# Shared expert of the last four tiles moved behind the decoder loop

## The chip, the cores and the metric

The kernel runs on one core of one Trainium2 chip. The metric is device time in microseconds (us) of one execution. PE is TensorE (PEld its weight loads), DVE is VectorE, ACT is ScalarE, POOL is GpSimd, SP is SyncE, which in this kernel issues most DMAs (SPq is its queue).

## The reference

A decoder layer on 4096 tokens of width 256, three layer norms, no mask between batches but a causal one in the first attention. The first attention runs over the 16 heads of a single token; the second is a cross attention with int8-rounded input and output; the last part is a mixture of 16 experts plus one shared expert.

```python
x = _layernorm(x + _L0_attn_ref(x, Wqkv, bqkv, Wout, bout), axis=-1)
x = _layernorm(x + _L0_xattn_ref(x, ctx_2048, wq, bq, wkv, bkv, wp, bp), axis=-1)
x = _layernorm(x + _L0_ffn_ref(x, Wg, W1, W3, W2, Ws1, Ws3, Ws2), axis=-1)
...
scores = jax.nn.softmax(xt @ Wg.T, axis=-1)          # router: top 2 of 4 groups, top 4 of 16 experts
h = jax.nn.silu(jnp.einsum('td,eid->eti', xt, W1)) * jnp.einsum('td,eid->eti', xt, W3)
expert_out = jnp.einsum('eti,edi->etd', h, W2)
y = jnp.einsum('etd,te->td', expert_out, combine)
z = jax.nn.silu(xt @ Ws1.T) * (xt @ Ws3.T) @ Ws2.T   # the shared expert, hidden width 352
return (y + z).reshape(B, S, D)
```

## The kernel before

All instructions are written out by hand, engine by engine; waits on semaphores set the order between engines, the order in the code sets it within an engine. There are three stages.

**The decoder loop** handles 32 tiles of 128 tokens, one new tile in each of 37 steps. It is a software pipeline: in step i tile i-1 (called `a_`) does its self attention, tile i-2 (`b`) its cross query and scores, tile i-3 (`c`) its cross mix, projection and second norm, tile i-4 (`d`) its router and the up half of the shared expert, tile i-5 (`e`) the down half of the shared expert, its ranks and its positions. Steps 32 to 36 drain the pipeline: no new tile comes in, and fewer tiles are left in each step.

The shared expert of a tile on its way: `shared_up` on PE (L589, eight matmuls into `ps_b`, later four into `ps_a`; each fp32 matmul is two rows or more in the trace), `shared_silu` on ACT (L792, with a load of the Silu table, after which L811 loads the Exp table again in the next step), `shared_gate` on DVE (L1331 and L1335, into the one buffer `sh_hidden`), `shared_down` on PE (L598, into `ps_a`), `shared_out` on DVE (L1342, into `base`), and a store of `base` to `sum_rows0` on SP (L417). On PE `emit` puts `shared_down(e)` between the transposes at the head of a step and the cross query product, and `shared_up(d)` between the cross scores and the attention transposes (L589).

The router of a tile on its way: `x2` comes from ACT (L847, after POOL's `rsqrt`), is transposed on PE (L565), copied to `x2_t` on ACT (L748), multiplied with `wg_t` on PE (L571, the logits), then come `neg_max`, the exponentials on ACT (L825), some fifteen small DVE instructions up to `member` (L1323), `ranks` on PE (L581) and `positions` on DVE (L1351 to L1365). POOL's `scatter` (L980) writes the tile's rows to `sorted_rows` at these positions, with four indirect DMAs; in a step it stands ahead of the `rsqrt` of tile `c`.

**Between the stages** DVE turns the counts of all tiles into a table: `tail` (L1419), then eleven small instructions and `entry_wide` (L1435), a transpose of it on PE (`entries_to_rows`, L671), and `eid` and `row_start`. SP waits for `tail`, and in 16 turns reads a number from it (L424) and issues a DMA that writes zero rows behind each expert's rows (L425). Only then does it load the first four blocks of sorted rows (`expert_rows`, L438 and L439).

**The expert stage** runs over 144 blocks of 128 sorted rows: transpose (L680), up (L710), silu, gate, transpose (L688), down (L719) and, on POOL, an indirect DMA that adds into `sum_rows` (L1024). Before its first block PE waits for the shared expert of the last tile. At the end the two sums are added, normed and stored.

Of the kernel before, what the change touches and what calls it, by code (L numbers as in the profile page):

```python
# [21 lines left out]
P = 128  # L22
TOKENS, DIM = 4096, 256
# [65 lines left out]
def decoder(nc, a, out):  # L89
    with ExitStack() as ctx:  # L90
# [172 lines left out]
        bias_part = prod[0:1, 0, 0:3 * BIASES // 2].bitcast(BF16).rearrange("p (k n) -> p k n", k=3)  # L263
        entry_wide = c_prob[:, 0:4 * P].rearrange("p (w c n) -> p w c n", w=2, c=2)
        row_in = k_blk[:, 1].rearrange("p k h m -> p (k h m)")[:, 0:RING * ROW].rearrange("p (s d) -> p s d", d=ROW)
        down = spare[:, 0:RING * DIM].rearrange("p (s d) -> p s d", d=DIM)
# [16 lines left out]
        ps_b = ps("ps_b", 512)  # L283


        diagonal = QUADS * (4 * HEADS + 4)
# [43 lines left out]
        def live(i, lag):  # L330

            return i is None or 0 <= i - lag < TILES

        def products(t, r):
# [26 lines left out]
        def _(sp):  # L361
# [28 lines left out]
            def emit(t, i):  # L390
                if live(i, -2):
                    load_tile(t.later(2))

                if i in (2, 4):
                    sp.dma_start(w13[:, i // 2 - 1], a["w13"][:, i // 2 - 1]).then_inc(S["experts_in"], 16)
                elif i == 5:
                    sp.dma_start(w2[:], a["w2"]).then_inc(S["experts_in"], 16)
                elif i == 1:
                    sp.dma_start(ws13[:], a["ws13"]).then_inc(S["shared_in"], 16)
                    for lo, hi in WS2_PIECES:  # L400
                        j, k = lo // HALF, lo // P
# [12 lines left out]
                if live(i, 5):  # L414
                    e = t.later(-5)
                    sp.wait_ge(S["sh_down_sb"], e.n + 1)
                    sp.dma_start(sum_dram[0][bass.ds(e.n * P + SPARE_ROWS, P), :], base[:, e.slot]).then_inc(base_stored[e.slot], 16)  # L417
# [23 lines left out]
            for i in range(RING):  # L441
                expert_rows(0, i)
            sp.wait_ge(S["tails_in"], 16 * (EXPERTS - FIRST_TAILS))
            with sp.Fori(1, PAIR_TILES // RING) as turn:
# [18 lines left out]
        def _(pe):  # L463
# [119 lines left out]

            def shared_up(bank, columns, t):

                for w in range(2):
                    for j, (at, width) in enumerate(columns):
                        for k in range(KC):
                            last = mm(bank[0:width, (w * len(columns) + j) * P:(w * len(columns) + j + 1) * P],  # L589
                                      ws13[:, k, w * SHARED + at:w * SHARED + at + width], x2_t[:, k],  # L590
                                      start=(k == 0), stop=(k == KC - 1))
                last.then_inc(S["sh_up_mm"], 1)

            def shared_down(t):
# [4 lines left out]
                last.then_inc(S["sh_down_mm"], 1)  # L599

            def emit(t, i):
                a_, b, c, d, e = (t.later(-k) for k in range(1, 6))
# [4 lines left out]
                if live(i, 2):  # L607
                    free(pe, S["sh_hidden"], 2 * b.n - 5)
                    transposed(ps_b, x_round, S["xint_ready"], S["xint_t_mm"], b)
                if live(i, 4):  # L610
                    transposed(ps_c, x2[:, d.ring], S["x2_ready"], S["x2_t_mm"], d)
                if live(i, 5):
                    shared_down(e)
# [6 lines left out]
                if live(i, 4):  # L620
                    product(ps_c, EXPERTS, x2_t, wg_t, S["x2_t_sb"], S["logit_mm"], d)
                if live(i, 3):
# [11 lines left out]
                if i == 4:  # L634
                    pe.wait_ge(S["shared_in"], 16 * (1 + len(WS2_PIECES)))
                if live(i, 4):
                    if i is None or i <= TILES:
                        alone(pe, S["vsum_sb"], d.n + 4, S["pe_waited"])
                    shared_up(ps_b, ((0, P), (P, P)), d)
# [14 lines left out]
                if live(i, 3):  # L654
                    product(ps_c, DIM, oint_t, wp_t, S["oint_t_sb"], S["proj_mm"], c)
                if live(i, 4):
# [38 lines left out]
            def expert_step(turn, c, i, e_before):  # L695
# [17 lines left out]
                if i is None or i >= 1:  # L713
                    if e_before is None:
                        e_before = expert_of(n - 1)
                    pe.wait_ge(S["ex_h_t_sb"], n)
                    free(pe, S["ex_down_sb"], n - 1)
                    for j in range(2):
# [4 lines left out]

            pe.wait_ge(S["sh_hidden"], 2 * TILES)
            entries_to_rows()
            pe.wait_ge(S["pos_ready"], TILES)
            pe.wait_ge(S["experts_in"], 48)
            pe.wait_ge(S["eid_ready"], 1)
            pe.wait_ge(S["sh_down_sb"], TILES)
            transpose_rows(0, 0, 0)  # L730
# [13 lines left out]
        def _(act):  # L744
# [53 lines left out]
            def emit(t, i):  # L798
# [3 lines left out]
                if live(i, 4):  # L802
                    free(act, S["sh_up_mm"], 2 * d.n)
                    out_of(flat(x2_t), ps_c[:, 0:DIM], S["x2_t_mm"], S["x2_t_sb"], d)
# [5 lines left out]
                if live(i, 4):  # L810
                    activate(exp_set[:], minus_one[:], ACT.Exp)  # L811
# [23 lines left out]
                if live(i, 1):  # L835
                    keys_out(a_, 1, range(ROW_HEADS)).then_inc(S["kv_sb"], 1)
                if live(i, 4):
                    shared_silu(ps_b, sh_gate[:, 0:2 * P], 2 * P, P, 2 * d.n)
# [9 lines left out]

            steps(emit)


# [202 lines left out]
        def _(dve):  # L1054
# [271 lines left out]

            def shared_gate(t):

                dve.wait_ge(S["sh_silu"], 2 * t.n + 1)
                free(dve, S["sh_down_mm"], t.n)  # L1330
                v.tensor_tensor(sh_hidden[:, 0:2].rearrange("p j n -> p (j n)"), sh_gate[:, 0:2 * P], ps_b[:, 2 * P:4 * P],  # L1331
                                ALU.mult).then_inc(S["sh_hidden"], 1)
                rows = SHARED_PARTS[2]
                dve.wait_ge(S["sh_silu"], 2 * t.n + 2)
                v.tensor_tensor(sh_hidden[0:rows, 2], sh_gate[0:rows, 2 * P:], ps_a[0:rows, P:2 * P], ALU.mult)\  # L1335
                    .then_inc(S["sh_hidden"], 1)

            def shared_out(t):

                dve.wait_ge(S["sh_down_mm"], t.n + 1)  # L1340
                free(dve, base_stored[t.slot], t.turn * 16)
                v.tensor_tensor(base[:, t.slot], ps_a[:, 0:DIM], x2[:, t.ring, 0:DIM], ALU.add).then_inc(S["sh_down_sb"], 1)  # L1342

            def positions(t, i):
# [23 lines left out]
            def emit(t, i):  # L1368
# [12 lines left out]
                def self_out_then_gate(t):  # L1381
                    yield from self_out(t)
                    if live(i, 4):
                        shared_gate(d)
                        yield
# [11 lines left out]
                those((cross_query, b, 2), (lambda t: positions(t, i), e, 5), (router_max, d, 4))  # L1397
                if live(i, 5):
                    shared_out(e)
# [3 lines left out]
                those((cross_softmax, b, 2), (router, d, 4), (self_out_then_gate, a_, 1), (cross_out, c, 3))  # L1403
                if live(i, 4) and not live(i, 1):
                    shared_gate(d)

# [33 lines left out]
            v.tensor_copy(row_start[:], ps_b[0:1, 2 * P:2 * P + PAIR_TILES]).then_inc(S["starts_ready"], 1)  # L1440


            def gate(pre, n, c, width, other):
# [124 lines left out]
```

## Time and profile before

| | us |
|---|---|
| median of 3 runs | 1084.5 (1082.24 to 1087.4) |
| the profiled execution | 1084.26 |
| its span in the trace | 1082.4 |
| decoder loop, up to the end of the last `base` | about 638 |
| from there to the first block of sorted rows in place | 638 to 659.8 |
| expert stage on PE | 659.9 to 1032 |
| final sums, norms and stores | 1032 to 1082.4 |

PE is busy 84% of the span, DVE 71%, POOL 62%, ACT 49%. The 40 slices of the page show PE at 9 tenths nearly throughout, with a dip in the slices from about 600 to 660 us, where its clock also shows 6 tenths. 1.9 us of the execution lie outside the span.

### The profile page before, as it was taken

How to read it: one execution, taken by the hardware profiler on the slowest of the kernel's cores; microseconds unless marked ns; L12 is line 12 of the kernel's file. 1: busy time of each engine (PE TensorE's matmuls, PEld its weight loads, DVE VectorE, ACT ScalarE, POOL GpSimd, SP SyncE). 2: the span in 40 equal slices, each digit the busy share in tenths (PEclk: the TensorE clock that was granted, in tenths of full speed). 3: DMA queues.
4: the chain of work that ended last, by engine and by line, in shares of the span. 5: the costliest groups of instructions: out<-in, count | busy, mean ns of one | idle time of the engine just before them, and what ended most of it. 6: DMA issues, size and time to landing. Idle time of an engine off the chain costs nothing. (4 is left out here: it accounts for less than half of the span.)

```text
span 1082.4 us, 25279 instructions
## 1 busy us (share of the span) xinstructions
PE 911.2 (84%) x6554; PEld 698.3 (65%) x6585; DVE 773.6 (71%) x2809; ACT 534.3 (49%) x1313; POOL 671.6 (62%) x794
## 2 busy tenths in 40 slices
PE   3689939999999999999998645999999999999910
PEld 1367727777777777777777544777777777777700
DVE  5579749898999999898989742555565555655554
ACT  0357737777777777777777611222222222222214
POOL 4655727787877777787875431656656565656643
PEclk9899969999999999999999966999999999999965
DMA  3042742212212121212151123666666666566577
GB/s 113 25 167 77 213 115 71 71 59 62 66 56 79 47 76 51 71 56 66 61 215 67 46 96 96 105 107 104 106 104 104 105 103 108 103 105 105 93 213 272
DMA packets 84598, 107.16 MB, mean 99 GB/s; under 512 B 10215, under 2 KB 74314, under 8 KB 84171
## 3 DMA queue, kind: packets, MB, share of 16 engines
q1 hardware_dynamic: 56339, 65.60, 20.2%
q0 software_dynamic: 26880, 36.32, 18.8%
q10 hardware_dynamic: 1296, 4.19, 1.0%
q8 instruction: 43, 0.70, 0.3%
q14 instruction: 40, 0.33, 0.1%
HBM read 52.57 MB, written 53.51 MB: 98 GB/s over the span
## 5 line engine op out<-in xcount | busy, mean ns | idle before, releaser
L1024 POOL DMA_INDIRECT sum_rows<-prod,sum_row x144 | 223.4, 1551 | 168.5 <-DVE sum_row L1461 122.9
L972 POOL TENSOR_TENSOR prod<-qk 128x256 f32<-128x256 f32 (+3 forms) x128 | 192.8, 1538 | 15.5 <-ACT qk L748 15.5
L980 POOL DMA_INDIRECT sorted_rows<-x,pos x128 | 132.3, 1033 | 55.4 <-issue 34.9
L719 PE MATMUL ps_a<-w,c_prob_t 88*128 x576 | 148.3, 379 | 0.7 <-DVE c_prob_t L1453 0.7
L719 PEld LDWEIGHTS ps_a<-w,c_prob_t 88*128 88x128 f32 x576 | 108.6, 189 | 39.8 <-issue 5.2
L748 ACT ACTIVATE k_blk<-ps_kv 128x256 f32<-128x256 f32 x144 | 55.3, 384 | 138.7 <-PE ps_kv L680 138.6
L1149 DVE TENSOR_REDUCE ps_qkv<-prod 128x16 f32<-128x256 f32 (+3 forms) x128 | 98.7, 817 | 11.4 <-POOL prod L972 11.4
L710 PE MATMUL ps_qkv<-w,k_blk 128*128 x288 | 99.8, 469 | 0.0
L710 PE MATMUL ps_score<-w,k_blk 128*128 x288 | 97.7, 462 | 0.0
L774 ACT ACTIVATE k_blk<-ps_kv,k_bias_blk,k_scale_blk 128x128 f32<-128x128 f32 x256 | 95.4, 454 | 0.1
L1470 DVE TENSOR_SCALAR prod<-ps_a,hit_gate 128x256 f32<-128x256 f32 x144 | 69.7, 484 | 33.3 <-PE ps_a L719 31.9
L680 PE MATMUL ps_kv<-ident,k_blk 128*128 128x128 f32 x288 | 57.7, 282 | 18.8 <-DMA k_blk<-sorted_rows 16.7
L1447 DVE TENSOR_TENSOR k_blk<-k_blk,ps_qkv 128x176 f32<-128x176 f32 x72 | 24.4, 338 | 64.4 <-ACT k_blk L860 64.4
L589 PEld LDWEIGHTS ps_b<-x_t,ws 128*128 128x128 f32 x512 | 62.3, 199 | 12.0 <-issue 11.9
L589 PE MATMUL ps_b<-x_t,ws 128*128 128x128 f32 x512 | 68.5, 289 | 0.0
L472 PE MATMUL ps_qkv<-wqkv,xt_in 128*128 128x512 f32 x128 | 65.8, 639 | 2.6 <-DVE ps_qkv L1122 1.8
L680 PEld LDWEIGHTS ps_kv<-ident,k_blk 128*128 128x128 f32 x288 | 36.6, 143 | 43.2 <-issue 32.8
L1453 DVE COPY c_prob_t<-ps_c 88x256 f32<-88x256 f32 x144 | 59.6, 414 | 4.7 <-PE ps_c L688 4.0
L959 POOL TENSOR_TENSOR veps<-mv,eps 128x1 f32<-128x1 f32 x64 | 11.7, 184 | 81.1 <-DVE mv L1195 81.0
L860 ACT ACTIVATE k_blk<-ps_qkv 128x176 f32<-128x176 f32 x72 | 22.8, 317 | 78.9 <-PE ps_qkv L710 78.9
L1447 DVE TENSOR_TENSOR k_blk<-k_blk,ps_score 128x176 f32<-128x176 f32 x72 | 24.3, 338 | 51.4 <-ACT k_blk L860 51.3
L710 PEld LDWEIGHTS ps_qkv<-w,k_blk 128*128 128x128 f32 x288 | 49.6, 192 | 17.3 <-issue 0.5
(227 smaller groups left out, 2170.3 us busy)
## 6 DMA issues: line engine op xcount, KB each, us to landing
k_blk<-sorted_rows SPq DMA_DIRECT2D x144, 133.0 KB, 2.1
w<-in_w SPq DMA_DIRECT2D x3, 2816.0 KB
w<-sum_rows SPq DMA_DIRECT2D x14, 512.0 KB, 6.4
sum_rows<-zeros SPq DMA_DIRECT2D x8, 528.0 KB, 4.6
xt_in<-in_x_t SPq DMA_DIRECT2D x32, 128.0 KB, 2.5
ctx_in<-in_ctx_t SPq DMA_DIRECT2D x32, 128.0 KB
x_in<-in_x SPq DMA_DIRECT2D x32, 128.0 KB, 2.2
sum_rows<-base SPq DMA_DIRECT2D x32, 128.0 KB, 2.6
```

The costliest lines, as they stand in the source:

```text
L472: mm(ps_qk, xt_in[:, t.slot, k], wqkv[:, k, 0:2 * DIM], start=(k == 0), stop=False)
L589: last = mm(bank[0:width, (w * len(columns) + j) * P:(w * len(columns) + j + 1) * P], ws13[:, k, w * SHARED + at:w * SHARED + at + width], ...
L680: last = nc.tensor.transpose(ps_kv[:, k * P:(k + 1) * P], row_in[:, c % RING, k * P:(k + 1) * P], ident[:])
L710: last = mm(up[:, 0:SHARED], row_t[:, c % 2, k], w13[:, k, bass.ds(e * SHARED, SHARED)], start=(k == 0), stop=(k == KC - 1))
L719: last = mm(ps_a[:, 0:DIM], hidden_t[0:HALF, (c - 1) % 2, j], w2[:, j, bass.ds(e_before * DIM, DIM)], start=(j == 0), stop=(j == 1))
L774: last = activate(k_blk[:, t.slot, k, h], ps_kv[:, k * P:(k + 1) * P], ACT.Identity, bias=k_bias_blk[:, k, h:h + 1], scale=k_scale_blk[:, ...
L972: last = g.tensor_tensor(products(t, r), q[:, 4 * r:4 * r + 4].unsqueeze(2).broadcast_to(shape), k[:, 0:m].unsqueeze(1).broadcast_to(shape ...
L980: g.indirect_dma_start(out=sorted_dram, out_offset=bass.IndirectOffsetOnAxis(ap=pos[:, t.ring, j:j + 1], axis=0), in_=x2[:, t.ring], in_of ...
L1024: g.indirect_dma_start(out=sum_dram[c % SUMS], out_offset=bass.IndirectOffsetOnAxis(ap=sum_row[:, k:k + 1], axis=0), in_=down[:, k], in_of ...
L1149: last = v.tensor_reduce(raw[:, 4 * r:4 * r + 4, 0:4 * (r + 1)], products(t, r), axis=X, op=ALU.add)
L1453: v.tensor_copy(hidden_t[0:rows, c % 2, 0:chunks].rearrange("p j n -> p (j n)"), ps_c[0:rows, 0:chunks * P]).then_inc(S[pre + "_h_t_sb"], 1)
L1470: v.tensor_scalar(down[:, c % RING], ps_a[:, 0:DIM], hit_gate[:, c % 2:c % 2 + 1], None, ALU.mult)\
```

## The change

The shared expert of tiles 28 to 31 (`LATE = TILES - RING`) leaves the loop. `x2_t` of these four tiles is kept in `late_t`, and their results in `late_base`; both lie in the half of `prod` that the self products no longer use by then. Their up products go to banks that are free behind the cross attention (`late_banks`), two pairs in turn. On PE `late_up(28)` stands in step 35, behind the logits of tile 31; `late_up(29)` stands behind the loop, then `entries_to_rows`, and then down and up in turn. ACT's eight silus stand behind its loop, and the reloads of the Exp table in steps 33 to 35 go. DVE gates tile 28 between `entry_wide` and `eid`, and the others behind `row_start`. SP stores the four results behind the first four loads of sorted rows. The wait for the shared expert moves from the head of the expert stage to its first down product.

```diff
+        late_t = prod[:, 0, 0:RING * DIM].rearrange("p (s k n) -> p s k n", s=RING, k=KC)
+        late_base = prod[:, 0, RING * DIM:2 * RING * DIM].rearrange("p (s d) -> p s d", s=RING)
...
+        late_banks = ((ps_qk, ps_score[:, 0:512]), (ps_score[:, 512:1024], ps_kv))
...
+        LATE = TILES - RING
...
-                if live(i, 5):
-                    e = t.later(-5)
+                e = t.later(-5)
+                if in_loop(e, i, 5):
                     sp.wait_ge(S["sh_down_sb"], e.n + 1)
...
+            for i in range(LATE, TILES):
+                e = Tile(0, i)
+                sp.wait_ge(S["sh_down_sb"], e.n + 1)
+                sp.dma_start(sum_dram[0][bass.ds(e.n * P + SPARE_ROWS, P), :], late_base[:, e.ring]).then_inc(base_stored[e.slot], 16)
             sp.wait_ge(S["tails_in"], 16 * (EXPERTS - FIRST_TAILS))
...
+            def late_up(n):
+
+                t = Tile(0, n)
+                if n == LATE:
+                    pe.wait_ge(S["mix2_ready"], TILES)
+                    pe.wait_ge(S["prob_t_sb"], 2 * TILES)
+                elif n == LATE + 1:
+                    pe.wait_ge(S["kv_sb"], TILES)
+                else:
+                    pe.wait_ge(S["sh_hidden"], 2 * (n - 1))
+                wide, narrow = late_banks[t.slot]
+                shared_up(wide, ((0, P), (P, P)), t, late_t[:, t.ring])
+                shared_up(narrow, ((2 * P, SHARED - 2 * P),), t, late_t[:, t.ring])
+
+            def late_down(n):
+                pe.wait_ge(S["sh_down_sb"], n)
+                shared_down(Tile(0, n))
...
-                    free(pe, S["sh_hidden"], 2 * b.n - 5)
+                    if not is_late(e, i):
+                        free(pe, S["sh_hidden"], 2 * b.n - 5)
...
-                if live(i, 5):
+                if in_loop(e, i, 5):
                     shared_down(e)
...
+                if i == TILES + 3:
+                    late_up(LATE)
...
+                    if i == 1:
+                        pe.wait_ge(S["sh_down_sb"], TILES)
...
-            pe.wait_ge(S["sh_hidden"], 2 * TILES)
+            late_up(LATE + 1)
             entries_to_rows()
+            for n in range(LATE, TILES):
+                late_down(n)
+                if n + 2 < TILES:
+                    late_up(n + 2)
...
-            pe.wait_ge(S["sh_down_sb"], TILES)
...
-                if live(i, 4):
+                if in_loop(d, i, 4) or i == TILES:
                     activate(exp_set[:], minus_one[:], ACT.Exp)
...
+            shared_gate(Tile(0, LATE), *late_banks[0])
             dve.wait_ge(S["rank_mm"], TILES + 1)
...
+            for n in range(LATE, TILES):
+                if n + 1 < TILES:
+                    shared_gate(Tile(0, n + 1), *late_banks[(n + 1) % 2])
+                late_out(Tile(0, n))
```

What stands on PE from the logits of tile 31 (L571 `x_t,wg_t`, step 35) to the first transpose of the expert stage (L680), before. L589 is the up product of tile 31, L598 its down product, the L581 pair its ranks, L671 `entries_to_rows`:

```order
L571 MATMUL ps_c<-wg_t,x_t 128x16 x2
L589 MATMUL ps_b<-x_t,ws 128x128 x8
L589 MATMUL ps_a<-x_t,ws 96x128 x4
L598 MATMUL ps_a<-ws,sh_hidden 128x256 x3
L581 MATMUL ps_c<-member,before 128x16
L581 MATMUL ps_c<-member,ones_b 128x16
L671 MATMUL ps_b<-ident,c_prob 128x128 x4
L680 MATMUL ps_kv<-ident,k_blk 128x128 x2
```

The same place in the change, where L593, L611, L620, L603, L714 and L723 are the same operations in that order (`prod` is `late_t`), up to the first of the last two down products:

```order
L593 MATMUL ps_c<-wg_t,prod 128x16 x2
L611 MATMUL ps_qkv<-prod,ws 128x128 x8
L611 MATMUL ps_score<-prod,ws 96x128 x4
L603 MATMUL ps_c<-member,before 128x16
L603 MATMUL ps_c<-member,ones_b 128x16
L611 MATMUL ps_score<-prod,ws 128x128 x8
L611 MATMUL ps_kv<-prod,ws 96x128 x4
L714 MATMUL ps_b<-ident,c_prob 128x128 x4
L620 MATMUL ps_a<-ws,sh_hidden 128x256 x3
L611 MATMUL ps_qkv<-prod,ws 128x128 x8
L611 MATMUL ps_score<-prod,ws 96x128 x4
L620 MATMUL ps_a<-ws,sh_hidden 128x256 x3
```

The up product ahead of the last ranks is now that of tile 28, no down product stands there any more, and the other late products have moved behind the ranks; behind these rows follow the up product of tile 31, two down products and L723, the expert stage.

On PE the head of step 33 before, with the transposes of tiles 31 and 29, the down product of tile 28, the query product of tile 31 and the ranks of tile 28:

```order
L565 MATMUL ps_b<-ident,x_round 128x128 x2
L565 MATMUL ps_c<-ident,x 128x128 x2
L598 MATMUL ps_a<-ws,sh_hidden 128x256 x3
L571 MATMUL ps_b<-wq_t,xint_t 128x256 x2
L581 MATMUL ps_c<-member,before 128x16
```

And in the change:

```order
L587 MATMUL ps_b<-ident,x_round 128x128 x2
L587 MATMUL ps_c<-ident,x 128x128 x2
L593 MATMUL ps_b<-wq_t,xint_t 128x256 x2
L603 MATMUL ps_c<-member,before 128x16
```

The down product between the transposes and the query product is gone; in the same way the up products and the other down products are gone from steps 32 to 34.

## Rows read from the trace of the kernel before

**Rows 1.** The chain that ended last, 540 to 665 us: start, us, what.

```profile
625.24 2.90 PE ps_a L598 x6
...
629.04 3.60 PE ps_b L589 x16
632.64 1.72 PE ps_a L589 x8
...
635.12 1.54 PE ps_a L598 x6
...
636.74 0.17 DVE row_of L1351
...
637.56 0.44 DVE base L1342
638.01 0.32 SPq L417
...
638.39 0.52 SPq L424
...
659.92 0.67 PE ps_kv L680 x2
...
661.80 2.36 PE ps_qkv L710 x4
```

**Rows 2.** Timeline of PE: start, us, line, what, [idle before <- releaser].

```profile
599.08 0.44 PE L565 MATMUL ps_b<-ident,x_round 128*128 128x128 f32 x2 [3.12 <-DVE sh_hidden L1331]
...
599.57 1.46 PE L598 MATMUL ps_a<-ws,sh_hidden 128*128 128x256 f32 x6
600.87 0.38 PE L571 MATMUL ps_b<-wq_t,xint_t 128*128 128x256 bf16 x2
...
604.29 2.05 PE L589 MATMUL ps_b<-x_t,ws 128*128 128x128 f32 x16
...
613.15 1.53 PE L598 MATMUL ps_a<-ws,sh_hidden 128*128 128x256 f32 x6 [0.56 <-DVE sh_hidden L1335]
...
623.95 0.44 PE L565 MATMUL ps_c<-ident,x 128*128 128x128 f32 x2 [2.48 <-ACT x L847]
...
628.03 1.01 PE L571 MATMUL ps_c<-wg_t,x_t 128*128 128x16 f32 x4
...
641.17 2.05 PE L671 MATMUL ps_b<-ident,c_prob 128*128 128x128 f32 x8 [4.47 <-DVE c_prob L1435]
```

**Rows 3.** Timeline of DVE, the same columns.

```profile
598.62 0.41 DVE L1331 TENSOR_TENSOR sh_hidden<-sh_gate,ps_b 128x256 f32<-128x256 f32 x1
...
608.29 0.48 DVE L1245 SCALAR_TENSOR_TENSOR resid<-ps_c,o_scale,x_bp 128x256 f32<-128x256 f32 x1 [0.48 <-PE ps_c L571]
...
609.39 0.18 DVE L1252 BATCH_NORM_AGGREGATE mv<-stats 128x2 f32<-128x6 f32 x1
...
634.00 0.22 DVE L1323 TENSOR_REDUCE member<-ps_qkv 128x16 bf16<-128x64 f32 x1
```

**Rows 4.** Timeline of ACT, the same columns.

```profile
599.56 0.47 ACT L769 ACTIVATE xint_t<-ps_b,minus_round 128x256 bf16<-128x256 f32 x1 [1.13 <-PE ps_b L565]
...
624.49 0.38 ACT L748 ACTIVATE x_t<-ps_c 128x256 f32<-128x256 f32 x1 [0.59 <-PE ps_c L565]
```

**Rows 5.** Timeline of POOL, the same columns.

```profile
606.66 0.98 POOL L980 DMA_INDIRECT sorted_rows<-x,pos  x1 [1.96 <-issue]
...
610.20 0.20 POOL L959 TENSOR_TENSOR veps<-mv,eps 128x1 f32<-128x1 f32 x1
```

**Rows 6.** Waits: engine, line, releaser: us in total, times, longest.

```profile
POOL sorted_rows L980 <- issue: 34.9, 121, 2.0
```

**Rows 7.** Busy time of PE, PEld, DVE, ACT, POOL by stretch, PEclk, DMA share, GB/s.

```profile
624.00:625.00 1.00, 0.39 (x2) 0.15 (x2) 0.93 (x5) 0.49 (x2) 0.43 (x3) 0.86 0.00 0
...
634.00:635.00 1.00, 0.35 (x2) 0.00 (x1) 0.84 (x3) 0.27 (x1) 0.69 (x2) 0.52 0.23 72
...
665.00:666.00 1.00, 1.00 (x4) 0.88 (x5) 0.38 (x2) 0.00 (x0) 0.00 (x0) 0.66 0.00 0
```

More of the change, by code:

```diff
@@ L332, in live, with is_late, in_loop, turned @@
             return i is None or 0 <= i - lag < TILES
+        LATE = TILES - RING
+        def is_late(t, i):
+            return i is not None and t.n >= LATE
+        def in_loop(t, i, lag):
+            return live(i, lag) and not is_late(t, i)
+        def turned(t, i):
+            return late_t[:, t.ring] if is_late(t, i) else x2_t
         def products(t, r):
@@ L582, in ranks, with shared_up @@
                 last.then_inc(S["rank_mm"], 1)
-            def shared_up(bank, columns, t):
+            def shared_up(bank, columns, t, turned_rows=x2_t):
                 for w in range(2):
@@ L589, in shared_up @@
                             last = mm(bank[0:width, (w * len(columns) + j) * P:(w * len(columns) + j + 1) * P],
-                                      ws13[:, k, w * SHARED + at:w * SHARED + at + width], x2_t[:, k],
+                                      ws13[:, k, w * SHARED + at:w * SHARED + at + width], turned_rows[:, k],
                                       start=(k == 0), stop=(k == KC - 1))
@@ L620, in emit @@
                 if live(i, 4):
-                    product(ps_c, EXPERTS, x2_t, wg_t, S["x2_t_sb"], S["logit_mm"], d)
+                    product(ps_c, EXPERTS, turned(d, i), wg_t, S["x2_t_sb"], S["logit_mm"], d)
+                if i == TILES + 3:
+                    late_up(LATE)
                 if live(i, 3):
@@ L635, in emit @@
                     pe.wait_ge(S["shared_in"], 16 * (1 + len(WS2_PIECES)))
-                if live(i, 4):
+                if in_loop(d, i, 4):
                     if i is None or i <= TILES:
@@ L655, in emit @@
                     product(ps_c, DIM, oint_t, wp_t, S["oint_t_sb"], S["proj_mm"], c)
-                if live(i, 4):
+                if in_loop(d, i, 4):
                     if i is None or i <= TILES:
@@ L802, in emit @@
                 if live(i, 4):
-                    free(act, S["sh_up_mm"], 2 * d.n)
-                    out_of(flat(x2_t), ps_c[:, 0:DIM], S["x2_t_mm"], S["x2_t_sb"], d)
+                    if is_late(d, i):
+                        act.wait_ge(S["raw_ready"], TILES - 1)
+                    else:
+                        free(act, S["sh_up_mm"], 2 * d.n)
+                    out_of(turned(d, i)[:].rearrange("p k n -> p (k n)"), ps_c[:, 0:DIM], S["x2_t_mm"], S["x2_t_sb"], d)
                 if live(i, 3):
@@ L836, in emit @@
                     keys_out(a_, 1, range(ROW_HEADS)).then_inc(S["kv_sb"], 1)
-                if live(i, 4):
+                if in_loop(d, i, 4):
                     shared_silu(ps_b, sh_gate[:, 0:2 * P], 2 * P, P, 2 * d.n)
@@ L849, in _ @@
             steps(emit)
+            for n in range(LATE, TILES):
+                wide, narrow = late_banks[n % 2]
+                shared_silu(wide, sh_gate[:, 0:2 * P], 2 * P, P, 2 * n)
+                shared_silu(narrow, sh_gate[:, 2 * P:], P, SHARED_PARTS[2], 2 * n + 1)
             def rows_out(pre, n, c):
@@ L1325, in router, with shared_gate @@
                 yield
-            def shared_gate(t):
+            def shared_gate(t, wide=ps_b, narrow=ps_a):
                 dve.wait_ge(S["sh_silu"], 2 * t.n + 1)
                 free(dve, S["sh_down_mm"], t.n)
-                v.tensor_tensor(sh_hidden[:, 0:2].rearrange("p j n -> p (j n)"), sh_gate[:, 0:2 * P], ps_b[:, 2 * P:4 * P],
+                v.tensor_tensor(sh_hidden[:, 0:2].rearrange("p j n -> p (j n)"), sh_gate[:, 0:2 * P], wide[:, 2 * P:4 * P],
                                 ALU.mult).then_inc(S["sh_hidden"], 1)
@@ L1334, in shared_gate @@
                 dve.wait_ge(S["sh_silu"], 2 * t.n + 2)
-                v.tensor_tensor(sh_hidden[0:rows, 2], sh_gate[0:rows, 2 * P:], ps_a[0:rows, P:2 * P], ALU.mult)\
+                v.tensor_tensor(sh_hidden[0:rows, 2], sh_gate[0:rows, 2 * P:], narrow[0:rows, P:2 * P], ALU.mult)\
                     .then_inc(S["sh_hidden"], 1)
@@ L1342, in shared_out, with late_out @@
                 v.tensor_tensor(base[:, t.slot], ps_a[:, 0:DIM], x2[:, t.ring, 0:DIM], ALU.add).then_inc(S["sh_down_sb"], 1)
+            def late_out(t):
+                dve.wait_ge(S["sh_down_mm"], t.n + 1)
+                v.tensor_tensor(late_base[:, t.ring], ps_a[:, 0:DIM], x2[:, t.ring, 0:DIM], ALU.add).then_inc(S["sh_down_sb"], 1)
             def positions(t, i):
@@ L1382, in self_out_then_gate @@
                     yield from self_out(t)
-                    if live(i, 4):
+                    if in_loop(d, i, 4):
                         shared_gate(d)
@@ L1397, in emit @@
                 those((cross_query, b, 2), (lambda t: positions(t, i), e, 5), (router_max, d, 4))
-                if live(i, 5):
+                if in_loop(e, i, 5):
                     shared_out(e)
@@ L1403, in emit @@
                 those((cross_softmax, b, 2), (router, d, 4), (self_out_then_gate, a_, 1), (cross_out, c, 3))
-                if live(i, 4) and not live(i, 1):
-                    shared_gate(d)
             steps(emit)
@@ L1440, in _ @@
             v.tensor_copy(row_start[:], ps_b[0:1, 2 * P:2 * P + PAIR_TILES]).then_inc(S["starts_ready"], 1)
+            for n in range(LATE, TILES):
+                if n + 1 < TILES:
+                    shared_gate(Tile(0, n + 1), *late_banks[(n + 1) % 2])
+                late_out(Tile(0, n))
             def gate(pre, n, c, width, other):
```

1 line of the change is left out of this document (removed).

## Prediction

> **What bounds the kernel now.** I read the chain of waits first, then the timeline of each engine over 575 to 665 us, then the clock by the microsecond. The chain can be followed back from the end to 625 us. From 659.92 us on it is PE's expert stage and the final stores, which the change doesn't touch. Ahead of that stands a purely serial stretch: SP's first read of `tail` at 638.39, sixteen turns of reading and issuing, and the first block of sorted rows, which PE takes up at 659.92 [rows 1]. These 21.5 us are one engine's instruction stream; they move as a block with the moment at which `tail` is ready. In them PE does 2.05 us of work (the last of [rows 2]).
>
> What sets `tail` is the last tile's way through the drain steps 33 to 36, and there the chain shows the shared expert: L598 for 2.90 us, L589 for 3.60 and 1.72, L598 for 1.54, then `row_of` at 636.74, `base` and SP's store L417 ahead of L424 [rows 1]. None of it is needed for `tail`; it stands in the way because engines take their instructions in order.
>
> **The change, part by part.** Four terms.
>
> *1. Steps 33 and 34, up to `x2_t` of tile 31.* In step 33 PE waits until DVE has gated tile 28: the gate at 598.62 takes 0.41 us and the transposes start behind it, at 599.08 [rows 2, 3]. Without the gate: 0.4 earlier. Then L598 stands from 599.57 to 600.87 ahead of the query product, though its input is there at 599.56 + 0.47 = 600.03 [rows 2, 4]: another 0.85. Tile 31's query, scores and softmax, and tile 30's mix with them, come 1.25 earlier. Next the up product of tile 29, 2.05 us from 604.29, holds tile 30's output transposes, so that DVE waits 0.48 for the projection [rows 2, 3]; that goes. Tile 30's second variance, on DVE until 609.57, thus comes 1.25 + 0.48 = 1.75 earlier. POOL takes it up at 610.20 [rows 3, 5], 0.65 late, since tile 28's scatter is still running, and that scatter holds an odd pause of 1.96 us ahead of its second DMA. Such pauses number 121 and sum to 34.9 us, 0.29 each [rows 6]; this is the one long one. Without it the scatter, whose positions also come 1.25 earlier, is done in time, and the normed tile 30 comes 1.75 + 0.65 = 2.4 earlier; if the pause recurs, 1.25. I take 2.4, by the other 120. Then in step 34 L598 at 613.15, 1.4 us until the ranks behind it, is gone ahead of tile 31's mix [rows 2]. Tile 31 runs from there to its `x2_t` in a chain of its own; the up product of tile 30 lies in a wait of PE for DVE, and costs nothing there. Term 1: 2.4 + 1.4 = **3.8 us** (2.65 with the pause).
>
> *2. Steps 35 and 36, from `x2_t` of tile 31 to SP's first read.* Before: 624.49 + 0.38 = 624.87 [rows 4] to 638.39 [rows 1], 13.5 us. After, at the clock of those rows (half): ranks and logits 1.15 (the 1.01 of [rows 2] and a start), then PE runs `late_up(28)`, which is just what L589 did there, 3.60 + 1.72 = 5.3 [rows 1], ranks 0.2, and from `row_of` to SP's read 638.39 - 636.74 = 1.65 less `base` 0.35 and the store 0.32 [rows 1], 0.95. Sum 7.6. The router can't undercut that by much: `member` ends at 634.22 [rows 3], 5.2 after the logits end at 629.04, 4.85 without `base`. So 5.3, not 4.85, decides: moving `late_up(28)` ahead of the ranks costs about half a microsecond. Term 2: 13.5 - 7.6 = **5.9 us**. At the full clock the logits take half and the router decides: 6.7.
>
> *3. What is moved.* It must fit between tile 31's logits and the first block of rows. The logits end at 629.04 - 3.8 - 3.0 (the 4.15 from `x2_t` to there, now 1.15) = 622.2. The first rows are taken at 659.9 - 9.7 = 650.2. So there are 28 us. An up product is 2.05 + 1.72 / 2 = 2.9 us at full clock and 5.3 at half, a down product 1.4 (1.46 less an overlap) and 2.9 [rows 1, 2], the table's transposes 1.0 and 2.05. With four tiles: 18.2 us all at full clock, 35 all at half. The clock fell at about 624.7 (0.86 over that microsecond) and rose at about 635.0 (0.52), with PE at work nearly all the time from 625.24 on; after the idle stretch PE began at 659.92 and the clock rose at about 665.7 (0.66) [rows 1, 7]. With 10.3 us at half: 18.2 + 5.2 = 23.4, and 2 for the round trips over ACT and DVE that the alternating banks don't cover, mainly that of the last tile: 25.4. It ends near 647.6, under the tails, and costs nothing, with 2.6 us to spare. Without that cover each microsecond counts in full. Beside it: silu and gate (ACT 0.65, DVE 0.7 a tile) run while both engines are idle; `entries_to_rows` stands behind `late_up(29)`, perhaps 5 us later than it could, but `row_start` is needed by SP only 18 us after `tail`. SP's four stores, 0.32 each, stand behind the first four row loads and ahead of the fifth, which PE wants four blocks (10 us) later; queued behind their wait is only that. POOL's first indirect addition waits for them to land; PE's first result comes later still.
>
> *4. The first expert blocks.* PE began them at half clock, until 665.7 [rows 7]. If late work keeps the clock up, the first up product, 2.36, and the two sets of transposes ahead of it, 0.67 each [rows 1], take half: 1.9 us gained at most; if not, nothing. I take 0, the state shown after a pause.
>
> Sum: 3.8 + 5.9 = **9.7 us**, against the profiled execution 1084.26 (0.2 below the median shown, inside the runs' spread): 1074.5. Bounds of the terms: 2.65 + 5.9 = 8.55 to 3.8 + 6.7 + 1.9 = 12.4, so 1071.9 to 1075.7.
>
> **Rivals.**
>
> *The clock falls earlier.* With the shared products gone PE is idler in steps 33 to 36. It idled 3.12 us before 599.08 and kept its clock (the down product behind took 1.46, not 2.90), but lost it at 624.7 after a rest of 2.48 [rows 1, 2, 7], so the rows don't decide it. At half clock from step 33's end, the logits and mix of step 34, two sets of transposes and a projection on tile 31's way double: about 0.6 + 1.1 + 0.8 + 1.1 = 3.6 us. Gain 6.1, time 1078.2.
>
> The Trainium skill ("TensorE: Matmul & The Clock Gate", section "HAM oscillation — how this bites in real kernels") warns that matmul work cut up by waits falls back to the halved clock, and advises to keep it dense; it speaks against thinning out the drain, and would give 1078.2, this rival. The trace bears it out at 624.7 and not at 599.
>
> *The late block doesn't fit.* If PE stays at half clock all through, 35 + 2 us from 622.2 end at 659.2, 9 us after the rows: gain 0.7, time 1083.5. For it: the clock took 10 us to rise last time. Against: it did rise, under the same products.
>
> *Slower.* The late block runs serially: each tile up 5.3, silu and gate 0.8 (as before 635.12), down 2.9, result 1.3, no overlap, half clock: 10.3 x 4 + 2.05 = 43.3 us. It ends at 665.5, and the expert stage starts 5.6 us later than before: 1090. It decides from a block of 659.9 - 622.2 = 37.7 us on. Against it: `late_up(n + 2)` stands between the down products in PE's order, and the two pairs of banks are distinct.
>
> *It frees nothing.* If another wait in the drain (POOL's scatter chain, SP) ends just behind the shared expert, `tail` moves by 2 us or less: about 1083. Against: DVE waits for PE and PE for DVE's gates in these steps, and POOL's work shifts with DVE's positions.
>
> **How the numbers follow.** Forecast 0.63 (1071 to 1076), earlier clock fall 0.17 (1078), no fit 0.08 (1083.5), frees nothing 0.08 (1083), slower 0.04 (1090). Half a per cent, 5.4 us, is about what a measurement of this kernel tells from no change. Faster by more, below about 1079: the forecast and, of the clock rival, what lies below its edge, 0.63 + 0.14 = 0.77. Within: 0.20. Slower: 0.03, as part of that case stays within. The range takes in the terms' bounds, the clock rival and part of the misfit, widened by the runs' spread of 2.5 us: 1071 to 1081.
>
> **What would show it.** Step 33's query product about 1.25 us earlier and no wait for `sh_hidden`; `member` of tile 31 followed at once by ranks; SP's first tail read near 628.7; first rows taken by PE near 650; the last `late_down` ended before that. Wrong if PE's clock is at half from 605 on, if PE and not the DMA ends the wait ahead of the first block, or if SP's 21.5 us stretch.

## The result, and the profile after

The changed kernel takes 1082.03 us (median of 20 runs, 1080.3 to 1084.8), the kernel before 1087.38 (median of 20 runs, 1082.24 to 1097.54); the ratio is 0.9949, 95% interval 0.9936 to 0.9963. That is 5.35 us faster, about the half per cent (5.4 us) that was set as the limit of what can be told, though the interval excludes a ratio of 1. 9.7 us and a time of 1074.5 were forecast. The miss of 7.5 us has two parts: 4.35 us of gain that are missing, and 3.1 us of base, since the profiled execution of the kernel before, 1084.26, from which the sum was made, lies that far below the median of 20 runs.

The profiled execution of the changed kernel takes 1081.83 us, its span 1080.1. On the chain that ended last, the second half of the drain looks as forecast: no L620 (the down product) and no L611 (the up product) stands on it any more, and SP's first read of `tail` follows the router of tile 31 (start, us, what; it answers to [rows 1]).

```profile
628.06 0.61 ACT x L898
628.71 0.70 PE ps_c L587 x2
629.50 0.39 ACT prod L796
630.38 0.88 PE ps_c L593 x4
633.71 0.47 DVE g_one L1344
637.47 0.47 SPq L442
...
659.35 0.68 PE ps_kv L723 x2
...
661.23 2.36 PE ps_qkv L753 x4
```

From the end of ACT's copy of tile 31 (629.50 + 0.39 = 629.89, `prod` is `late_t`) to SP's first read at 637.47 are 7.6 us; before they were 13.5 [rows 1, 4]. But that copy, at 624.49 before [rows 4], now starts at 629.50. What was won behind it was lost ahead of it, and the row block comes only 0.57 us earlier, at 659.35 for 659.92.

PE's timeline (start, us, line, what, [idle before <- releaser]) shows where; it answers to [rows 2].

```profile
591.58 0.66 PE L587 MATMUL ps_a<-ident,attn 128*128 128x128 f32 x2 [2.69 <-DVE attn L1236]
...
592.71 2.07 PE L694 MATMUL ps_a<-wout,attn_t 128*128 128x256 f32 x4
...
594.79 1.91 PE L593 MATMUL ps_c<-wp_t,oint_t 128*128 128x256 f32 x4
...
602.40 0.61 PE L593 MATMUL ps_b<-wq_t,xint_t 128*128 128x256 bf16 x2
...
606.66 1.98 PE L580 MATMUL ps_score<-k_blk,q_t 64*64 64x256 f32 x16
...
617.99 1.93 PE L565 MATMUL ps_qkv<-v_blk,c_prob_t 128*64 128x34 f32 x32
...
623.29 2.08 PE L593 MATMUL ps_c<-wp_t,oint_t 128*128 128x256 f32 x4 [0.56 <-ACT oint_t L817]
...
636.22 0.18 PE L603 MATMUL ps_c<-member,before 128*128 128x16 bf16 x1 [0.15 <-DVE member L1379]
...
652.23 1.54 PE L620 MATMUL ps_a<-ws,sh_hidden 128*128 128x256 f32 x6 [1.16 <-DVE prod L1403]
659.35 0.66 PE L723 MATMUL ps_kv<-ident,k_blk 128*128 128x128 f32 x2 [5.58 <-DMA k_blk<-sorted_rows]
```

In step 32 the kernel before has these rows, with the up product of tile 28 (L589) in the place where PE now waits 2.69 us for `attn`:

```profile
588.23 3.16 PE L589 MATMUL ps_b<-x_t,ws 128*128 128x128 f32 x16
591.23 0.38 PE L565 MATMUL ps_a<-ident,attn 128*128 128x128 f32 x2
...
592.08 1.13 PE L651 MATMUL ps_a<-wout,attn_t 128*128 128x256 f32 x4 [0.26 <-ACT attn_t L748]
```

The products on tile 31's way now take 1.6 to 1.9 times as long: wout 2.07 for 1.13, the query product 0.61 for 0.38 [rows 2]. That begins in step 32, ahead of the end of step 33, from which on the prediction doubted the clock. The granted clock by stretch (busy time of PE, PEld, DVE, ACT and POOL, then PEclk, DMA share, GB/s; it answers to [rows 7]), the kernel before first:

```profile
590.00:595.00 5.00, 4.75 (x32) 4.08 (x32) 4.62 (x13) 3.54 (x10) 1.44 (x2) 0.94 0.17 64
600.00:605.00 5.00, 5.00 (x69) 4.02 (x68) 3.66 (x17) 3.35 (x9) 1.48 (x4) 1.00 0.09 30
610.00:615.00 5.00, 2.29 (x15) 1.83 (x14) 2.50 (x13) 3.50 (x8) 1.72 (x8) 1.00 0.09 32
625.00:630.00 5.00, 4.76 (x17) 4.07 (x18) 0.94 (x8) 1.91 (x5) 0.00 (x0) 0.50 0.00 0
```

And the kernel after:

```profile
590.00:595.00 5.00, 3.38 (x10) 2.46 (x11) 3.95 (x11) 3.65 (x10) 1.92 (x2) 0.50 0.22 82
600.00:605.00 5.00, 3.64 (x28) 2.72 (x28) 3.54 (x20) 2.44 (x5) 1.34 (x6) 0.63 0.00 0
610.00:615.00 5.00, 4.04 (x12) 2.74 (x12) 3.77 (x16) 1.23 (x3) 3.04 (x6) 0.50 0.23 82
625.00:630.00 5.00, 1.05 (x3) 0.29 (x2) 3.32 (x18) 0.98 (x2) 1.54 (x7) 0.50 0.08 27
640.00:645.00 5.00, 4.30 (x33) 4.14 (x33) 2.87 (x12) 0.56 (x3) 3.18 (x4) 1.00 0.61 217
```

In these two profiles both kernels fall to half (1.2 of 2.4 GHz) in the same place of step 32, near 587. The kernel before was back at full within 590 to 595 (0.94), with PE at work through the up product of tile 28; the changed kernel wasn't (0.50), and apart from about 598 to 601 stayed at half through steps 32 to 35.

### The profile page after: what moved, and what is told of

It reads as the page before. It is cut to its first block, busy times and chain, and to the rows that moved or that the text cites. A ratio compares the mean times of both kernels' runs of the same rounds, so it can differ in the third digit from the quotient of the medians.

```text
span 1080.1 us, 25294 instructions
## 1 busy us (share of the span) xinstructions
PE 919.7 (85%) x6584; PEld 702.5 (65%) x6585; DVE 774.6 (72%) x2809; ACT 527.1 (49%) x1304; POOL 672.1 (62%) x794
## 4 chain that ended last, share of the span: by engine, by line
PE 47%; DVE 32%; issue 6%; DMA 6%; ACT 4%; POOL 3%; SPq 2%; DVEq 0%; ACTq 0%; POOLq 0%
PE ps_a L764 11%; PE ps_score L753 8%; PE ps_qkv L753 8%; DVE ps_qkv L1205 7%; PE ps_a L694 4%; PE ps_kv L723 3%; PE ps_c L593 3%; PE ps_c L731 3%; DMA sum_rows<-base 2%; DMA out_rows<-k_blk 2%; POOL rstd L1017 2%; PE ps_a L587 1%; DVE resid L1301 1%; DVE ps_qkv L1225 1%; ACT prob L873 1%
## 5 line engine op out<-in xcount | busy, mean ns | idle before, releaser
L723 PE MATMUL ps_kv<-ident,k_blk 128*128 128x128 f32 x288 | 57.6, 281 | 7.4 <-DMA k_blk<-sorted_rows 5.6
L587 PE MATMUL ps_a<-ident,attn 128*128 128x128 f32 x64 | 14.2, 306 | 55.4 <-DVE attn L1236 55.4
L916 ACT ACTIVATE k_blk<-ps_score 128x176 f32<-128x176 f32 x72 | 22.9, 318 | 76.8 <-PE ps_score L753 76.8
L753 PEld LDWEIGHTS ps_score<-w,k_blk 128*128 128x128 f32 x288 | 49.5, 192 | 16.2 <-issue 0.7
```

The costliest lines, as they stand in the source:

```text
L723: last = nc.tensor.transpose(ps_kv[:, k * P:(k + 1) * P], row_in[:, c % RING, k * P:(k + 1) * P], ident[:])
L753: last = mm(up[:, 0:SHARED], row_t[:, c % 2, k], w13[:, k, bass.ds(e * SHARED, SHARED)], start=(k == 0), stop=(k == KC - 1))
```

## Experiments

The theory: the shared products gave back PE's full clock in step 32 and held it through steps 33 and 34; taking them out costs term 1 and more, by the clock alone. The rival: the drain is set by DVE, ACT and POOL, and the clock is incidental. A third: the two first profiles differ by chance. In what follows "the stretch" is the time from the start of the cross scores of step 32 to the first transpose of a row block. It leaves out what executions differ by ahead of the drain. It was 659.92 - 586.71 = 73.2 us before and 659.35 - 587.24 = 72.1 after. Each median below is of 6 to 12 executions, and each ratio is to executions of the kernel before in the same series.

| kernel | median, us | ratio to before, 95% |
|---|---|---|
| before again | 1086.16 | 0.9992 (0.9970 to 1.0014) |
| after again | 1082.52 | 0.9957 (0.9938 to 0.9976) |
| up product again | 1078.43 | 0.9906 (0.9877 to 0.9934) |
| wait for rows filled | 1081.88 | 0.9943 (0.9916 to 0.9971) |
| all waits filled | 1072.94 | 0.9875 (0.9847 to 0.9903) |
| half filled | 1078.41 | 0.9924 (0.9895 to 0.9954) |
| before, filled | 1079.68 | 0.9942 (0.9924 to 0.9960) |
| three tiles late | 1082.66 | 0.9952 (0.9929 to 0.9975) |
| all waits filled, second series | 1073.57 | 0.9870 (0.9838 to 0.9903) |
| drain filled alone | 1075.69 | 0.9898 (0.9866 to 0.9931) |
| filled, POOL's order changed | 1073.63 | 0.9871 (0.9840 to 0.9902) |

**Both kernels again.** No edit.

> The kernel before once more, unchanged, for a second profile of it. Clock theory (TensorE's granted clock in the drain decides how much the change gives): the clock pattern of the first profile is the kernel's own and comes back: full from about 591 to 624 us, half from about 625 to 635 and from 638 to 665; first row block on PE near 660, span near 1082 to 1088. Rival (the first profile of before was a lucky one, and other runs of before have half clock in steps 32 to 34 too): half clock somewhere in 591 to 624, first row block near 664, span near 1087.

> The changed kernel once more, unchanged. Clock theory: half clock again from about 588 through 597 and from 601 to 635 us, wout and projection of step 32 about 2 us each, SP's first tail read near 638.5, first row block near 659.4, time 1082. Rival (chance): full clock in steps 32 to 34 this time, tail read near 630 and a time near 1074.

The changed kernel repeats itself: the stretch is 661.37 - 589.32 = 72.1 us again, wout takes 2.08. The kernel before doesn't: in its second profile the stretch is 663.92 - 588.37 = 75.6 us, and the clock falls a second time, in step 34, where the first profile showed full:

```profile
614.84 1.87 PE L598 MATMUL ps_a<-ws,sh_hidden 128*128 128x256 f32 x6 [0.56 <-DVE sh_hidden L1335]
...
616.60 1.01 PE L571 MATMUL ps_c<-wg_t,x_t 128*128 128x16 f32 x4
617.54 1.93 PE L543 MATMUL ps_qkv<-v_blk,c_prob_t 128*64 128x34 f32 x32
619.40 3.62 PE L589 MATMUL ps_b<-x_t,ws 128*128 128x128 f32 x16
```

In [rows 2] that L598 took 1.53. So neither side of the question was wholly right: the return of the clock in step 32 is the same in both profiles of the kernel before, but how long it then holds differs between executions. Of 71 executions of the kernel before in these series, the 30 with a mean granted clock of 0.943 or more have a median of 1085.0 us, the 31 below 0.940 one of 1089.2. The profile on which the prediction rests had 0.945.

**The up product again, for nothing.** The changed kernel, with PE's up products of steps 32 to 34 repeated in their old places; nobody reads them.

```diff
+                if live(i, 4) and is_late(d, i) and i < TILES + 3:
...
+                    up_again(ps_b, ((0, P), (P, P)), d)
...
+                if live(i, 4) and is_late(d, i) and i < TILES + 3:
...
+                    up_again(ps_a, ((2 * P, SHARED - 2 * P),), d)
```

> The changed kernel, and in steps 32, 33 and 34 PE does the up product of tiles 28, 29 and 30 once more, for nothing, at the place where the kernel before had it (nobody reads the result). PE gets more work and nothing else changes. Clock theory: the clock comes back near 591 and stays full to about 622; wout and projection of step 32 take 1.1 us again, not 2; tile 31's x2_t comes near 621 to 622 instead of 629.5, SP's first tail read near 629.5 instead of 638.5, time 1073 to 1075. Rival (DVE, ACT and POOL set the drain, the clock is incidental): the added products only stand in the way, by 0.5 us in step 33; tail read 638 to 640, time 1082 to 1083.

More work on PE makes the kernel 4 us faster: 1078.43 for 1082.03 to 1082.52. That speaks against the rival, which expected no gain. The gain is half of what was expected, since the clock still falls, from step 33 on. In the profile (the slowest of its six executions, 1082.36) wout takes 1.13 at full clock, then PE waits 2.66 us at the head of step 33 and goes on at half. In step 32 the clock doesn't fall at all here, so that this profile shows it kept up and not brought back. Its stretch is 660.98 - 590.09 = 70.9 us; most of the 4 us between the medians can't be seen in it:

```profile
595.32 1.13 PE L706 MATMUL ps_a<-wout,attn_t 128*128 128x256 f32 x4 [0.25 <-ACT attn_t L812]
...
601.91 0.69 PE L587 MATMUL ps_b<-ident,x_round 128*128 128x128 f32 x2 [2.66 <-DVE x_round L1216]
...
607.43 1.99 PE L580 MATMUL ps_score<-k_blk,q_t 64*64 64x256 f32 x16
```

**All waits filled, and half.** In the changed kernel PE multiplies for nothing in nearly every wait from step 32 to the first row block, and in the second run half as often.

```diff
+            def fill(n):
+                for _ in range(n):
+                    mm(ps_b[:, 0:P], ws13[:, 0, 0:P], late_t[:, 0, 0], start=True, stop=True)
...
+                if i == TILES + 1:
+                    fill(13)
+                if i == TILES + 2:
+                    fill(8)
+                if i == TILES + 3:
+                    fill(12)
...
+                    fill(10)
...
+            fill(16)
             transpose_rows(0, 0, 0)
```

> The changed kernel, with products for nothing on PE in nearly all of its waits from step 32 to the first row block: 10, 13, 6, 8, 8, 12, 6, 3 and 16 of them in turn, and pairs in the short waits for ACT (each about 0.26 us at full clock). Clock theory: the clock stays full from step 32 to the expert stage, and the stretch from the cross scores of step 32 to the first row block, 72.1 us in both profiles of the changed kernel and 73.2 and 75.6 in those of the kernel before, comes down to about 63.5 to 65; with the first blocks at full clock (1.9) the time is 1072 to 1074. Rival (the clock is incidental): 72 us or more in that stretch, time 1082 or more. Middle: if the clock falls all the same, the products take twice as long and stand in the way: 1078 to 1085.

> As the run with all waits filled, with half as many products in each place. Clock theory: half the cover keeps the clock up only part of the time; time between the two, 1075 to 1080, with a wider spread between executions, and in the executions the higher mean clock goes with the shorter time. Rival: no change against the changed kernel, 1082.

1072.94 us, and 1073.57 in the second series (below). The stretch is 654.69 - 588.91 = 65.8 us. From 595 to 670 the clock is full throughout:

```profile
590.00:595.00 5.00, 4.75 (x33) 4.05 (x26) 4.77 (x15) 3.06 (x10) 3.04 (x4) 0.72 0.29 109
600.00:605.00 5.00, 3.84 (x52) 2.85 (x51) 3.72 (x21) 2.81 (x8) 1.47 (x7) 1.00 0.00 0
610.00:615.00 5.00, 3.76 (x30) 3.38 (x30) 2.94 (x18) 1.69 (x4) 3.14 (x9) 1.00 0.23 80
625.00:630.00 5.00, 4.67 (x44) 4.51 (x43) 3.03 (x18) 2.69 (x6) 1.50 (x5) 1.00 0.01 3
655.00:660.00 5.00, 3.79 (x18) 2.51 (x17) 1.16 (x7) 1.55 (x5) 0.00 (x0) 1.00 0.55 176
```

DVE, ACT and POOL have the same instructions as in the changed kernel; only PE's idle time is filled, and 9 us have gone with it. With half the products it is 1078.41, between the two, as expected. Within its six executions clock and time don't go together, though (0.951 has both the shortest, 1075.65, and the longest, 1080.62). Over the 68 executions of the changed kernel and of those with edits to it, the mean granted clock and the time go together with a correlation of -0.91, but most of that lies between the kernels: with each kernel's own means taken off it is -0.50.

**The kernel before, filled.** The same for the kernel before, 11, 7, 9, 14 and 56 products in its waits and a few in the short ones.

```diff
+            fill(14)
             entries_to_rows()
+            fill(56)
```

> The kernel before with products for nothing on PE in its waits from step 33 to the first row block (11, 7, 9, 14 and 56, and a few in the short waits). It shows what the kernel before takes when its clock doesn't fall, so that the change can be priced at one clock. Clock theory: the half clock from 625 to 635 us goes (L598 1.4, logits 0.4, L589 2.3 less: about 4) and the first row blocks run at full clock (1.9): 5 to 6 us less, about 1080 to 1081, and a narrower spread than 1082 to 1092. Against the run of the changed kernel with all waits filled that leaves 7 to 9 us for the change at one clock, near the 9.7 forecast. Rival: 1085 to 1086 as without.

1079.68 us, where 1080 to 1081 was expected. The fill is worth 7.6 us to the kernel before too (1087.27 in that series). Only 2 to 4.4 of them lie in the stretch, which is 657.62 - 586.46 = 71.2 us here, after 73.2 and 75.6; where the rest comes from stays open. At a clock held up on both sides the change is worth 1079.68 - 1072.94 = 6.7 us, where 7 to 9 was expected. Part of this is the first row blocks, for which the profile of the filled kernel before is at half again (655 to 660: 0.51). In the stretch it is 71.2 - 65.8 = 5.4 us.

**Three tiles late.** `LATE = TILES - 3`: tile 28 keeps its shared expert in the loop, and so step 32 its up product. The order of the late waits, the reload of the Exp table and the banks of the first late tile go along.

```diff
-        LATE = TILES - RING
+        LATE = TILES - 3
...
```

> The change for three tiles instead of four (LATE = TILES - 3): tile 28's shared expert stays in the loop, so step 32 has its up products and step 33 its down product as before. Clock theory: the clock is back near 591 as in the kernel before and step 32 runs as before; with idle steps 33 and 34 it may fall there as in the changed kernel. Down product and gate of tile 28 cost 1.25 us in step 33. Time 1079 to 1082, at or below the changed kernel. Rival (the clock is incidental, the shared work on the path is all that counts): 1.25 us slower than the changed kernel, 1083.5.

1082.66 us, the same as with four, where 1079 to 1082 was expected and 1083.5 by the rival. Step 32 runs at full clock here (wout 1.13), but the clock falls behind the wait at the head of step 33, where tile 28's down product stands on the way at 2.77 us:

```profile
595.27 1.13 PE L694 MATMUL ps_a<-wout,attn_t 128*128 128x256 f32 x4 [0.25 <-ACT attn_t L796]
...
602.27 0.69 PE L587 MATMUL ps_b<-ident,x_round 128*128 128x128 f32 x2 [3.06 <-DVE sh_hidden L1387]
...
603.18 2.77 PE L620 MATMUL ps_a<-ws,sh_hidden 128*128 128x256 f32 x6
```

Perhaps the clock that is saved in step 32 pays for that product and no more; with one profile this isn't shown, and the time doesn't tell the theories apart here.

**The first row blocks.** Once with only the wait for the first rows filled, once with all waits but that one.

```diff
             pe.wait_ge(S["eid_ready"], 1)
+            pe.wait_ge(S["starts_ready"], 1)
+            for k in range(16):
+                mm(ps_b[:, 0:P], ws13[:, 0, 0:P], late_t[:, 3, 0], start=True, stop=True)
             transpose_rows(0, 0, 0)
```

The other is the kernel with all waits filled, without its `fill(16)` and the wait for `starts_ready` in this place.

> The changed kernel with 16 products for nothing (about 4 us at full clock) on PE behind the last late down product, in the wait for the first sorted rows. Term 4 of the prediction: if the clock is still full there and stays so, the first expert blocks run at full clock from 659.4 on instead of from 666, which gives up to 1.9 us: about 1080. If the clock falls with the wait for rows that is left, or the fill doesn't reach it, 1082 as before; if the fill ends behind the rows, up to 1 us slower.

> The run with all waits filled once more, as the measure for the next two. Clock theory: 1073 again, clock 0.956 to 0.962.

> As the run with all waits filled, without the 16 products ahead of the first row block. Term 4 of the prediction (first expert blocks at full clock are worth up to 1.9 us): PE is then idle for 5 to 6 us there, the clock falls as in the first profiles, the first up product takes 2.4 instead of 1.35 and the first transposes 0.66 instead of 0.44; 1 to 2 us slower than with all waits filled, 1074 to 1075. Rival (the clock stays up all the same, or the first blocks wait for something else): 1073.

Filled alone it changes little, 1081.88: in its profile the clock fell all the same, in the middle of the first up product, which took 2.18. Taken away from the kernel with all waits filled it costs 1075.69 - 1073.57 = 2.1 us, and the profile shows the half clock:

```profile
655.46 0.66 PE L745 MATMUL ps_kv<-ident,k_blk 128*128 128x128 f32 x2 [5.54 <-DMA k_blk<-sorted_rows]
...
657.13 2.55 PE L775 MATMUL ps_qkv<-w,k_blk 128*128 x4
```

With that wait filled the up product took 1.35. The 1.9 us that term 4 gave as the most were near that.

The profile of the first of these two kernels shows one thing more. Up to the rows its instructions are those of the changed kernel, but its clock doesn't fall near 587: it is full until about 595.7, and falls there, behind the wait for `attn`:

```profile
595.52 0.48 PE L587 MATMUL ps_a<-ident,attn 128*128 128x128 f32 x2 [3.25 <-DVE attn L1239]
...
596.47 2.08 PE L694 MATMUL ps_a<-wout,attn_t 128*128 128x256 f32 x4
```

So the fall during the cross scores of step 32, near 587 in the first two profiles, comes in some executions and not in others (in nine of the thirteen profiles). With it or without it, wout of step 32 takes 1.13 us in the ten profiles in which PE has shared products or fill in that wait, and 2.07 to 2.08 in the three in which it has none. Where the clock had fallen, these products brought it back; where it hadn't, they kept it up.

**POOL's order.** All waits filled, and in steps 33 and 34 the reciprocal root stands ahead of the scatter.

```diff
+                last_two = i in (TILES + 1, TILES + 2)
-                if live(i, 5):
+                if live(i, 5) and not last_two:
                     scatter(e)
...
+                if last_two:
+                    scatter(e)
```

> As the run with all waits filled, and on POOL in steps 33 and 34 the reciprocal root of tiles 30 and 31 stands ahead of the scatter of tiles 28 and 29 instead of behind it. Theory on what is left of term 1: POOL's scatter of tile 28 with its pause of 1.96 us (in every profile so far at its second DMA) ends 1.07 us behind the variance of tile 30, and the scatter of tile 29 0.18 behind that of tile 31; so x2 of tile 31 comes 1.1 to 1.25 us earlier, time about 1072, and the pause goes where the second DMA goes or where the code place is. Rival (the scatter is not on the path, or its delay comes back behind the tails since the rows of tiles 28 and 29 are sent later): 1073 or more.

In the profile tile 31's `x2` reaches PE 0.87 us earlier: its transposes start at 622.01 - 587.08 = 34.9 us into the stretch for 624.71 - 588.91 = 35.8. The stretch is 652.25 - 587.08 = 65.2. The median is the same as without, 1073.63, where 1072 was expected: 0.6 us of the drain can't be told there, and in the profile the first row block ran at half clock again. So in this profile the scatter was on the path once the clock held, but what taking it off is worth in the time stays open. POOL's timeline:

```profile
609.14 0.19 POOL L1040 TENSOR_TENSOR veps<-mv,eps 128x1 f32<-128x1 f32 x1 [8.10 <-DVE mv L1336]
...
611.06 1.05 POOL L1061 DMA_INDIRECT sorted_rows<-x,pos  x1 [0.67 <-issue]
614.06 0.98 POOL L1061 DMA_INDIRECT sorted_rows<-x,pos  x1 [1.96 <-issue]
615.35 0.96 POOL L1061 DMA_INDIRECT sorted_rows<-x,pos  x1 [0.30 <-issue]
```

## Why the prediction was wrong

**Term 1, 3.8 us: this is the step that failed.** It worked out what leaves tile 31's way in steps 33 and 34, at the durations of the kernel before, that is at full clock. That the removed products were also what kept the clock up, or brought it back, was not in the sum. The prediction looked for the fall from step 33's end on; in the changed kernel step 32 already ran at half. From the start of the stretch, PE takes up `x2` of tile 31 after 37.2 us in the first profile of before, 39.9 in the second, 41.5 and 41.4 in those of after, and 40.4 where only the wait for rows is filled (the same instructions up to there). So 3.8 us earlier became 0.5 to 4.2 later.

Also with the clock held, the term was too large: 35.8 us with all waits filled, 1.4 earlier than in the first profile. Another 0.87 are POOL's scatter: I took 2.4 and not 1.25 because a pause of 1.96 us in one scatter was the one long one of 121. It stands ahead of the second DMA of tile 28's scatter in all thirteen profiles, also where that scatter was moved, so it goes with that DMA and isn't chance; its cause isn't known. Some 0.45 are the fill's own: its products at half clock in step 32 hold the transposes of `attn` until 4.97 us into the stretch, for 4.52 before; in the profile of the drain filled alone, without that fall of the clock, PE takes up `x2` after 35.2. About 1 us of the 3.8 isn't found.

**Term 2, 5.9 us: right in size, but not in what ends it.** 13.5 became 7.6, to the tenth, at half clock. `late_up(28)` took 3.76 and 1.43, and the ranks behind it still waited 0.15 us for `member`: the router decided, and not the up product ahead of the ranks as forecast. That the sum came out to the tenth all the same is luck. Some of the 5.9 is the half clock of the kernel before: with both kernels filled the two times are 11.52 and 7.15, and the term is 4.4. SP's stretch behind it grew by 21.9 - 21.5 = 0.35 us.

**Term 3, no cost: right.** The last down product ended at 653.8, 5.6 us ahead of the rows, though nearly all of the first late up product ran at half clock; the clock was full from about 636 to 655. The rivals that it doesn't fit, and that it runs serially, are out.

**Term 4, 0 to 1.9:** 0 in the changed kernel, 2.36 us for the first up product as before; 2.1 where the waits were filled.

**The rivals.** "The clock falls earlier" was the right mechanism, at too late a place, too small a size and too low a chance: 3.6 us were charged for step 34, while wout, two projections, scores, mix and transposes of three steps took 1.6 to 1.9 times as long. Its gain of 6.1 lies near the 5.35 between the medians, but not near the 2.4 between the two profiled executions (1084.26 and 1081.83), from whose kind of rows it was worked out. The Trainium skill ("TensorE: Matmul & The Clock Gate", section "HAM oscillation — how this bites in real kernels") warns that matmul work cut up by waits falls back to the halved clock. The traces agree where the clock fell behind the wait of 3.25 us near 595.7. The row by which the prediction doubted this, 3.12 us of rest ahead of 599.08 with the clock kept, came from a kernel in which the removed products stood before and behind that rest.

**The signs named:** wrong was to be "PE's clock at half from 605 on", and it was so. The query product was to come 1.25 earlier and came 1.0 later in the stretch (602.40 - 587.24 = 15.2 for 600.87 - 586.71 = 14.2); ranks did follow `member` at once, and the DMA still ends the wait for the first block.

## What to carry to other kernels

When work is taken off an engine's way on PE, ask first what it does for PE's clock: read the granted clock with the products around each wait, and price the stretch around and behind the edit at both levels. Where PE waits again and again on a serial chain, products for nothing in those waits can be worth more than the edit: here 9 us, for 1072.9 us in all, against 5.35 for the change; they should end before what PE waits for is there (in step 32, at half clock, they held the transposes of `attn` up by 0.45 us). And take the base from several runs: one profile can be the lucky one.

## What was not expected of the hardware

The clock also moved against what PE was doing at the time. In the changed kernel it was full again from about 598 to 601, while PE stood idle behind a stretch of doubled products, and it fell as the work returned:

```profile
596.50 1.72 PE L550 MATMUL ps_score<-ident,c_prob 128*128 128x128 f32 x8
601.19 0.64 PE L587 MATMUL ps_b<-ident,x_round 128*128 128x128 f32 x2 [2.98 <-DVE x_round L1200]
```

The transposes at 601.19 took 0.64, their time at half; the stretch from 595 to 600 shows a granted clock of 0.71. The second profile of the changed kernel shows the same (2.94 us of rest at 603.27, then 0.58 and 0.63 for the transposes). Full clock that came while the engine rested was worth nothing. And the spread of the times goes with how the clock varies in the drain: before, where the two profiles differ, 1082 to 1097; after, at half in most of the drain in both, 1080 to 1085; filled, at full, 1070 to 1076. That the one causes the other isn't shown.
